# Attention with two heads as 64-row tiles, four-pass scores and maxima of two heads at once

**Profiler page.** One profiled execution on the slowest core, in us unless ns is written; L12 is line 12 of the kernel. 1 busy time (PEld: TensorE's weight loads), 2 busy tenths in 40 slices (PEclk: granted clock), 3 DMA queues, 4 the chain that ended last, 5 costly groups with the idle time before them and its releaser, 6 DMA issues. The chain is left out here.

```text
span 2344.0 us, 30848 instructions
## 1 busy us (share of the span) xinstructions
PE 2069.7 (88%) x9074; PEld 1221.3 (52%) x9074; DVE 1703.2 (73%) x2256; ACT 1188.4 (51%) x1512; POOL 1295.2 (55%) x851
## 2 busy tenths in 40 slices
PE   4999999999999999999997899999488887877757
PEld 2555555555555545454554688887343433433346
DVE  5787878787787877777785354443279998989965
ACT  3757566666666666666663222322446455462231
POOL 1666666666665656566666232222067768595652
PEclk9999999999999999999998899999689999999975
DMA  2210101010101010101011212110333343334311
GB/s 80 86 41 27 40 27 40 27 40 27 40 27 40 27 40 27 45 25 42 27 40 56 81 48 73 58 49 5 118 107 128 135 136 132 129 124 141 122 41 41
DMA packets 49710, 148.82 MB, mean 63 GB/s; under 512 B 6209, under 2 KB 7489, under 8 KB 48257
## 3 DMA queue, kind: packets, MB, share of 16 engines
q1 hardware_dynamic: 49664, 148.27, 18.5%
HBM read 124.92 MB, written 23.33 MB: 63 GB/s over the span
## 5 line engine op out<-in xcount | busy, mean ns | idle before, releaser
L306 POOL TENSOR_TENSOR a_acc<-a_acc,a_e 128x1024 f32<-128x1024 f32 (+3 forms) x256 | 502.8, 1964 | 289.0 <-ACT a_e L373 278.2
L373 ACT ACTIVATE a_e<-a_ps 128x1024 f32<-128x1024 f32 (+3 forms) x384 | 346.1, 919 | 389.0 <-PE a_ps L463 207.4
L1233 POOL TENSOR_TENSOR m_hc<-m_hs,m_cs 128x1024 f32<-128x1024 f32 x128 | 303.1, 2371 | 155.5 <-DVE m_hs L1571 141.5
L478 PE MATMUL a_po<-a_e,a_v 128*64 128x512 f32 (+3 forms) x1536 | 341.6, 556 | 0.3 <-ACT a_e L373 0.3
L462 PE MATMUL a_ps<-a_qa,a_ka 128*128 128x512 f32 (+3 forms) x768 | 319.1, 416 | 7.7 <-DVE a_xl L524 4.4
L552 DVE TENSOR_REDUCE a_part<-a_pm 128x1 f32<-128x512 f32 (+3 forms) x512 | 286.1, 585 | 43.1 <-PE a_pm L437 20.3
L1571 DVE TENSOR_TENSOR_SCAN m_hs<-m_pa,m_px 128x1024 f32<-128x1024 f32 x128 | 292.9, 2288 | 32.6 <-issue 18.4
L437 PE MATMUL a_pm<-a_ka,a_qa 128*128 128x512 f32 (+3 forms) x768 | 285.5, 424 | 28.0 <-DVE a_part L552 14.2
L463 PE MATMUL a_ps<-a_qb,a_kb 128*128 128x512 f32 (+3 forms) x768 | 284.6, 371 | 0.0
L1262 ACT ACTIVATE m_pa<-m_dt,m_av 128x1024 f32<-128x1024 f32 x128 | 143.2, 1119 | 263.9 <-DVE m_hs L1571 263.7
L1456 PE MATMUL m_py<-m_hc,m_idf 128*128 128x512 f32 x512 | 254.1, 621 | 7.1 <-POOL m_hc L1233 6.8
(11 more groups left out here) (196 smaller groups left out, 3618.3 us busy)
## 6 DMA issues: line engine op xcount, KB each, us to landing
m_cs<-readout_rows SPq DMA_DIRECT2D x128, 512.0 KB, 3.6
a_xb<-in_xT SPq DMA_DIRECT2D x33, 512.0 KB, 4.0
attended<-a_ots SPq DMA_DIRECT2D x64, 256.0 KB, 2.1
f_ot<-attended SPq DMA_DIRECT2D x8, 2048.0 KB, 7.9
a_w<-in_wpk SPq DMA_DIRECT2D x33, 257.0 KB, 2.7
a_e<-in_xT SPq DMA_DIRECT2D x4, 512.0 KB, 8.7
f_xt<-in_x_tok SPq DMA_DIRECT2D x8, 256.0 KB, 7.7
f_raw<-in_w_hid SPq DMA_DIRECT2D x2, 1024.0 KB, 8.2
```

Of the source, the lines that this page charges most:

```text
L306: pool.tensor_tensor(acc[:, c, :, lo:BANK], before[:, :, lo:BANK], e[:, slot, :, lo:BANK], ALU.add).then_inc(add_done, 1)
L373: act.activation(e[:, slot, :, lo:BANK], ps[:, s, :, lo:BANK], ACT.Exp).then_inc(s_free, 1)
L478: m = pe.matmul(po[h * DK:(h + 1) * DK, lo:BANK], v[:, slot, j, h * DK:(h + 1) * DK], e[:, exp_no(0, c, j) % ESLOTS, h, lo:BANK], start=(j ...
L1233: pool.tensor_tensor(hc[:, s % HC, :], hs[:, s % HS, :], cs[:, s % CS, :], ALU.mult).then_inc(hc_done, 1)
```

**Timings so far.**

| what | us |
| --- | --- |
| median of the runs | 2345.5 |
| the profiled execution | 2346.03 |
| its span in the trace | 2344.0 |
| TensorE busy (PE) | 2069.7 (88%) |
| VectorE busy (DVE) | 1703.2 (73%) |
| GpSimd busy (POOL) | 1295.2 (55%) |
| ScalarE busy (ACT) | 1188.4 (51%) |

**Task.**

```python
b, n, _ = x.shape                       # 4, 1024, 128
h, dk, dv = 16, 64, 64
q = (x @ Wq + bq).reshape(b, n, h, dk).transpose(0, 2, 1, 3)
k = (x @ Wk + bk).reshape(b, n, h, dk).transpose(0, 2, 1, 3)
v = (x @ Wv + bv).reshape(b, n, h, dv).transpose(0, 2, 1, 3)
scores = jnp.einsum('bhqd,bhkd->bhqk', q / jnp.sqrt(jnp.float32(dk)), k)
# top: queries and keys of the first half see each other; bottom: causal
scores = jnp.where(half_causal_allowed(n), scores, -jnp.inf)
attn = jax.nn.softmax(scores, axis=-1)
out = jnp.einsum('bhqk,bhkd->bhqd', attn, v)
x = layernorm(x + out.transpose(0, 2, 1, 3).reshape(b, n, h * dv) @ Wo)
# then: gated feed-forward, a Mamba layer, a ternary feed-forward
```

**Change tried.** The two heads of a pair lie in rows 0 to 63 and 64 to 127 of the same tiles (qh, ql, kh, kl), and every matmul of scores and maxima takes 64 rows of one head. A score is four passes a head: high by high, high by rest, rest by high, ones by maximum. A maximum takes both heads at once, in two PSUM banks, and is reduced by one instruction. The additive mask is two passes of 64 rows a head. Scores of a step are of both heads, two key tiles follow one another, and the list of steps is new. Sums go to the projections' PSUM tile; ScalarE forms exp(-ln) of them, and VectorE makes a Newton step of two instructions instead of the reciprocal.

```diff
-        score 0 0 0, max 1 4, score 0 0 1
-        score 0 1 0, max 1 5, max 1 6, max 1 7, score 0 1 1, max 1 8, max 1 9, unit 0, sum -1, max 1 10, max 1 11, pv 0 0, pv 0 1
-        score 0 2 0, max 1 12, max 1 13, score 0 2 1, max 1 14, max 1 15, fold, invert -1 0
-        score 0 3 0, score 0 3 1, turn 1, unit 1, pv 0 2, pv 0 3, drain 0
-        score 1 0 0, score 1 0 1
-        score 1 1 0, invert -1 1, scale -1, score 1 1 1, max 0 0, max 0 1, unit 2, sum 0
-        score 1 2 0, max 0 2, max 0 3, score 1 2 1, pv 1 0
-        score 1 3 0, score 1 3 1
-        score 1 4 0, max 0 4, max 0 5, unit 3, score 1 4 1
-        score 1 5 0, max 0 6, max 0 7, pv 1 1, pv 1 2, invert 0 0, pv 1 3, values 0, turn 0, max 1 0, pv 1 4, score 1 5 1
-        score 1 6 0, score 1 6 1, values 1, pv 1 5, max 1 1, max 1 2
-        score 1 7 0, score 1 7 1, pv 1 6, split, invert 0 1, scale 0, pv 1 7, drain 1, max 1 3
+        max 1 6, score 0 0, score 0 1, max 1 7, pv -1 6, pv -1 7, drain -1, fold, unit 0, turn 1
+        score 0 2, score 0 3, unit 1, pv 0 0, pv 0 1, sum -1
+        max 0 0, score 1 0, score 1 1, max 0 1, pv 0 2, pv 0 3, drain 0, invert -1, unit 2
+        max 0 2, score 1 2, score 1 3, max 0 3, unit 3, pv 1 0, pv 1 1, scale -1
+        turn 0, score 1 4, max 1 0, score 1 5, max 1 1, pv 1 2, pv 1 3, sum 0
+        max 1 2, score 1 6, score 1 7, pv 1 4, pv 1 5, max 1 3, split, invert 0, values 0, max 1 4, values 1, max 1 5, scale 0
...
-        unit 0, unit 1, max 0 0, max 0 1, unit 2, max 0 2, max 0 3, unit 3, max 0 4, max 0 5
-        values 0, max 0 6, max 0 7, turn 0, values 1, max 1 0, max 1 1, max 1 2, max 1 3
+        unit 0, unit 1, max 0 0, unit 2, max 0 1, unit 3, max 0 2, max 0 3, values 0, turn 0, max 1 0, values 1
+        max 1 1, max 1 2, max 1 3, max 1 4, max 1 5
     """) + [("stage", b) for b in range(1, BATCH)]
-    END = read("sum -1, invert -1 0, invert -1 1, scale -1")
+    END = read("pv -1 6, pv -1 7, drain -1, sum -1, invert -1, scale -1")
...
-        qa = sb("a_qa", [P, 2, 2, CTX], F32R)
-        ka = sb("a_ka", [P, 2, 2, CTX], F32R)
-        qb = sb("a_qb", [P, 2, 2, CTX], F32R)
-        kb = sb("a_kb", [P, 2, 2, CTX], F32R)
+        qh = sb("a_qh", [P, 2, CTX], F32R)
+        ql = sb("a_ql", [P, 2, CTX], F32R)
+        kh = sb("a_kh", [P, 2, CTX], F32R)
+        kl = sb("a_kl", [P, 2, CTX], F32R)
+        mx = sb("a_mx", [P, CTX], F32R)
+        onr = sb("a_onr", [P, P], F32R)
...
+                act.activation((qh if query else kh)[:, slot, cols], pj[:, :], ACT.Identity,
+                               bias=w[:, slot, at:at + 1]).then_inc(pj_hi, 1)
...
+            def reciprocals(g, c):
+                n = sum_no(g, c)
+                act.wait_ge(pj_done, sum_turn(g, c) + 1)
+                act.activation(inv[:, :], pj[:, :], ACT.Ln).then_inc(logged, 1)
+                act.wait_ge(logged, 2 * n + 1)
+                act.activation(inv[:, :], inv[:, :], ACT.Exp, scale=-1.0).then_inc(logged, 1)
...
+            act.preload_act_table_set("natural_log_exp_and_others")
...
+            def hide(dst, mask):
+                for part in range(2):
+                    for h, rows in enumerate(HEAD):
+                        m = pe.matmul(dst[:, h, :], mkb[rows, part, :], mkb[rows, 2 + 2 * mask + part, :],
+                                      start=False, stop=part == 1)
+                return m
...
+            def score_max(g, slot, at, c, n):
+                t, k = (n // 2, n % 2) if c else (n, 0)
                 if n == 0:
-                    pe.wait_ge(pj_free, JOBS * g + (UNITS if c else 2) + 1)
-                pe.wait_ge(mx_free, turn + 1)
+                    pe.wait_ge(pj_hi, UNITS * g + (UNITS if c else 2))
+                if positive(at):
+                    pe.wait_ge(mx_free, at)
                 width = P * (t + 1) if k else BANK
-                q = qa[:, slot, h, c * BANK + t * P:c * BANK + (t + 1) * P]
-                m = pe.matmul(pm[:, turn_slot(c, n), 0:width], q, ka[:, slot, h, k * BANK:k * BANK + width],
-                              start=True, stop=k == 0)
+                for h, rows in enumerate(HEAD):
+                    m = pe.matmul(pm[:, h, 0:width], qh[rows, slot, c * BANK + t * P:c * BANK + (t + 1) * P],
+                                  kh[rows, slot, k * BANK:k * BANK + width], start=True, stop=k == 0)
                 if k:
-                    m = pe.matmul(pm[:, turn_slot(c, n), width - P:width], idb[:, :], mkb[:, 0, :],
-                                  start=False, stop=True)
+                    m = hide(pm[:, :, width - P:width], 0)
                 m.then_inc(mx_done, 1)
...
+            def score(g, slot, c, j):
                 lo = first_lo(c, j)
-                at = score_slot(g, (c, j))
-                if h == 0:
-                    pe.wait_ge(s_free, score_turn(g, (c, j)) + 1)
-                    if j == 0:
-                        pe.wait_ge(mx_free, max_turn(g if c else g - 1, "turn", c) + 1 + 2)
-                dst = ps[:, at, h, lo:BANK]
+                n = exp_no(g, c, j)
+                at = exp_no(0, c, j) % 2
+                if positive(n - 1):
+                    pe.wait_ge(s_free, n - 1)
+                if j == 0:
+                    if c:
+                        pe.wait_ge(mx_free, turn(is_max, g, "turn", 1) + 1)
+                    else:
+                        pe.wait_ge(mx_free, turn(is_max, g - 1, "turn", 0) + 1)
+                        pe.wait_ge(pj_free, turn(is_job, g - 1, "unit", UNITS - 1) + 1)
                 keys = slice(j * P, (j + 1) * P)
                 queries = slice(c * BANK + lo, (c + 1) * BANK)
                 diag = c == 1 and j >= 4
-                pe.matmul(dst, ka[:, slot, h, keys], qa[:, slot, h, queries], start=True, stop=False)
-                m = pe.matmul(dst, kb[:, slot, h, keys], qb[:, slot, h, queries], start=False, stop=not diag)
+                for h, rows in enumerate(HEAD):
+                    pe.matmul(ps[:, at, h, lo:BANK], kh[rows, slot, keys], qh[rows, slot, queries], start=True, stop=False)
+                for h, rows in enumerate(HEAD):
+                    pe.matmul(ps[:, at, h, lo:BANK], kh[rows, slot, keys], ql[rows, slot, queries], start=False, stop=False)
+                for h, rows in enumerate(HEAD):
+                    pe.matmul(ps[:, at, h, lo:BANK], kl[rows, slot, keys], qh[rows, slot, queries], start=False, stop=False)
+                for h, rows in enumerate(HEAD):
+                    m = pe.matmul(ps[:, at, h, lo:BANK], onr[rows, :], mx[rows, queries], start=False, stop=not diag)
                 if diag:
-                    m = pe.matmul(ps[:, at, h, lo:lo + P], idb[:, :], mkb[:, 1, :], start=False, stop=True)
-                if h == 1:
-                    m.then_inc(s_done, 1)
+                    m = hide(ps[:, at, :, lo:lo + P], 1)
+                m.then_inc(s_done, 1)
...
-                pe.wait_ge(add_done, (ADDS * g if c < 0 else adds_with(g, 0, 3)) + ESLOTS)
+                pe.wait_ge(pj_free, sum_turn(g, c))
+                pe.wait_ge(add_done, add_no(g, c, NT - 1 if c else 3) + 1)
                 for h in range(2):
-                    m = pe.matmul(ps[h * DK:(h + 1) * DK, score_slot(g, what), 0, :], ones[:, :],
-                                  acc[:, c % 2, h, :], start=True, stop=True)
-                m.then_inc(s_done, 1)
+                    m = pe.matmul(pj[h * DK:(h + 1) * DK, :], ones[:, :], acc[:, c, h, :], start=True, stop=True)
+                m.then_inc(pj_done, 1)
...
+                hi, lo = (qh, ql) if query else (kh, kl)
+                dve.wait_ge(pj_hi, UNITS * g + n + 1)
+                dve.scalar_tensor_tensor(lo[:, slot, cols], pj[:, :], w[:, slot, at:at + 1], hi[:, slot, cols].bitcast(F32),
+                                         ALU.add, ALU.subtract).then_inc(pj_free, 1)
...
+                dst = part[:, k, t, :] if c else nmc[:, 0, :, t]
+                dve.wait_ge(mx_done, at + 1)
+                dve.tensor_reduce(dst, pm[:, :, 0:width], AX.X, ALU.max, negate=True).then_inc(mx_free, 1)
...
+            def invert(g, c):
+                n = sum_no(g, c)
+                dve.wait_ge(logged, 2 * n + 2)
+                dve.tensor_tensor(pj[:, :], pj[:, :], inv[:, :], ALU.mult).then_inc(refined, 1)
+                if positive(n - 1):
+                    dve.wait_ge(scaled, n - 1)
+                dve.wait_ge(refined, n + 1)
+                dve.scalar_tensor_tensor(rs[:, c, :], pj[:, :], 2.0, inv[:, :], ALU.subtract, ALU.mult).then_inc(pj_free, 1)
```

More of the change, by code:

```diff
@@ L89, in ahead, with listed, is_job, is_max @@
             kind == "max" and (at[0] == 0 or at[1] < EARLY))
-    def pair_steps(first, last):
-        return [s for s in read(PAIR) if not (last and ahead(*s)) and not (first and s[1:2] == (-1,))]
+    MID = read(PAIR)
+    FIRST = [s for s in MID if s[1:2] != (-1,)]
+    LAST = [s for s in MID if not ahead(*s)]
     START = read("""
```

(197 more changed lines are left out.)

59 lines of the change are left out of this document (19 added, 40 removed).

**After the run.** Change in run time: +4.2%.

The changed kernel takes 2443.41 us (median of four runs, 2439.09 to 2452.5) against 2344.97 us (median of four runs before): ratio 1.0424, 95% interval 1.0394 to 1.0455. It is 98 us slower.

The account below looks back on a forecast made before the run. TensorE was taken to bound the attention stage (389.57 of 400 us busy); gains of 0.4, 1 and 1 us a pair against a 1.5 us wait were summed as 1.4 us a pair, 45 us in all: 2300 us, between 2225 and 2400.

Parts of the forecast that it names:

- row tiles run side by side: Attention scores: four passes on two 64-row tiles cost the same as two on the whole array for each head.
- The strongest way to the other side: Scores: row tiles don't overlap or weight loads don't hide; up to 9 us more a pair, about 2550 us; slower 0.29.
- a gain of 0.4 us a pair from passes: TensorE in attention: net of the maxima's passes, about 5.7 to 3.7 us a pair, less about 1.6 us for short tiles.
- 1 us from switches and semaphore points: Attention stage: fewer switches and semaphore points save 1 us a pair.
- the 1.6 us charged for narrow key tiles and doubled mask passes: TensorE: weight loads, 0.10 to 0.11 us apart, come twice per pass, costing about 1.6 us more a pair.
- a gain of 1 us a pair from fewer waits: TensorE in attention: less VectorE work is worth at most its time not busy, 10.4 of 400 us, some 1 us a pair.
- VectorE's work lies off the path: Attention: work taken from VectorE and ScalarE is off the path: reciprocals (115.5 us in 640), duplicated evictions (93.0 us, one form).
- 1.5 us for one maximum: After the second values step: a max takes both banks of its PSUM tile, so the maximum waits about 1.5 us for VectorE.
- 30.4 us a pair would fall to about 20: VectorE in attention: its busy time falls from 30.4 to about 20 us a pair.
- 1.4 us and 45 us: Attention stage, sum of the terms: about 37 us a pair, 1.4 less than about 38.1, 45 us in all.

**Why the prediction was wrong.**

The forecast was 2300 us, between 2225 and 2400, faster with a chance of 0.64; the kernel took 2443.41 us against 2344.97. All of the difference lies in the attention stage: from the last eviction of weighed values to the end both kernels take 1071 us.

**The main cause.** TensorE runs a fixed list of steps, and in the new list it stands still for VectorE 208.3 us in 1252, about 6.8 us in each of the pairs, where such waits took about 0.6 us a pair before (18.2 us in 1162). Three kinds make 198 of the 208 us. The first is the wait for the Newton step on the sums, the two VectorE instructions that replace the reciprocal: 63.9 and 26.4 us at its two places. They read the projections' only PSUM tile, and in VectorE's list they stand behind a maximum whose matmul comes late. The second is the wait for a maximum's reduce, which alone frees the maxima's only PSUM tile: 47.7 and 12.6 us. The third, 47.3 us, is the wait for the fold, the minimum of the two halves' maxima. With the first and third mended, and nothing else of the change (the two Newton instructions earlier in the list, the fold as a reduce with one input), the kernel took 2275.08 us, 168 us less and 3% faster than the kernel before. Moving the Newton instructions alone took it to 2333.4 us, 110 less; the fold alone to 2415.0, 28 less. With maxima spread out in the list as well, so that other steps stand between them, it took 2250.04 us.

**The account.** Over the length from the first to the last eviction of weighed values (1206.6 us before, 1309.6 after): TensorE's matmuls take 108 us less at the full clock (1176 against 1068, the latter from the kernel of 2275.08 us, which has the same matmuls and a clock of 0.99); they take 24 us more than that in the changed kernel, where the clock is lower (1092); and its time without work grew by 187 us (31 to 218). That is -108 + 24 + 187 = 103 us; the first eviction comes 4 us earlier than before, which leaves the 99 us by which the two spans differ. The split is an estimate from busy shares between 98 and 1150 us, good to some 10 us.

**Right: row tiles run side by side.** Passes of both heads on 64-row tiles start every 0.23 us at 512 columns, as one on the whole array did. The strongest way to the other side that was named, tiles that don't overlap, did not happen. The side came out as that rival had it, for another reason.

**Right in direction, too small: the passes.** The forecast was a gain of 0.4 us a pair from passes and 1 us from switches and semaphore points. Measured are 108 us in 32 pairs, 3.4 us a pair. The term that was mis-sized most is the 1.6 us charged for narrow key tiles and doubled mask passes, on the ground that weight loads come twice per pass. The loads of two row tiles don't queue up: pairs of loads follow one another 0.11 us apart, as single ones did. The key tiles of 256 and 128 columns, mask passes included, take 0.57 and 0.70 us (624.44 to 625.01 to 625.71) for both heads, 1.27 us together, where they took 0.75 and 0.63 us, 1.38 together, on the whole array.

**Wrong: the waits.** This is the step that failed. The sum had a gain of 1 us a pair from fewer waits, on the ground that VectorE's work lies off the path, and against it 1.5 us for one maximum: 0.5 us more waiting in all. Measured are 187 us in 32 pairs, 5.8 us more a pair. VectorE's load was taken as the measure: 30.4 us a pair would fall to about 20, so TensorE would wait less. The load did fall, to 22.6, and TensorE's time without work rose sevenfold. For the Newton step and the maxima, what sets the wait is the place in the list: how much stands between a step and the one that needs its PSUM tile free, on VectorE too. The waits for maxima were foreseen in kind and nearly in size: 1.5 us, against 2.0 measured in a pair (60.3 us in 30 pairs), though not right behind the second values step, where the next maximum did not wait, but at the one after it (1.11 us). For the Newton step the sum had no term, as the reciprocal was read as work off TensorE's path; it cost 3.0 us a pair (2.12 and 0.88). The fold had no term either. In the kernel before it was a reduce with one input (the row below), and with two inputs in SBUF it takes 1.9 us, which cost TensorE 1.6 us a pair.

```profile
L557 DVE TENSOR_REDUCE a_nmc<-a_part 128x8 f32<-128x16 f32 x28 | 4.8, 170 | 1.0
```

**Wrong: the addition.** The terms as stated, 0.4, 1 and 1 us gained against 1.5 us lost, make 0.9 us a pair or 29 us, which gives about 2316 us; the forecast took 1.4 us and 45 us. The slip is small beside the waits.

**Missed: the clock.** The granted clock was taken as 1.00 as before. In the changed kernel it dips for single stretches and is 0.98 from 98 to 1150 us; it is 0.94 with the fold mended alone, 0.99 with the Newton step moved, with the fold mended as well or not, and 1.00 with the maxima spread out too. It is back to full only when most waits are gone, and not step by step. How much of each gain is clock can be told only by this account of busy times; no run here holds the clock fixed.

**What to carry to other kernels.**

When a change rewrites the order in which all engines walk, the engine that bounds is read twice: its passes, and for each of its single-buffered tiles the steps between the one that fills it and the one that needs it free, on every engine of the chain, with what stands ahead of them in that engine's order. A falling load on the other engines says nothing of this. Work moved off a busy engine paid here only once what now released TensorE stood early enough in VectorE's own order.

**What the runs showed of the hardware that was not expected.**

**A small VectorE instruction with two inputs in SBUF is held until the GpSimd addition ends.** The fold (8 elements a partition) in all pairs of the changed kernel, with minimum, median and maximum in ns, then one of them and the addition beside it:

```profile
L556 DVE TENSOR_TENSOR a_nmc<-a_part x32: 1546/1878/1982, 49.7 to 1348.4; 128x8 f32<-128x8 f32 x32
...
597.68 1.86 DVE L556 TENSOR_TENSOR a_nmc<-a_part 128x8 f32<-128x8 f32 x1
...
597.16 2.36 POOL L297 TENSOR_TENSOR a_acc<-a_e 128x1024 f32<-128x1024 f32 x1 [6.79 <-ACT a_e L354]
```

It ends 0.02 us after the addition (599.54 and 599.52), and in all 32 pairs it ends 0.01 to 0.03 us after one. The later it starts in the addition, the shorter it is: 1.98 us when it starts 0.39 us into it, 1.55 us at 0.83. So the form alone doesn't set its length. As a reduce with one input, the same minimum takes 0.17 to 0.18 us, although an addition runs beside it every time there too. The Trainium skill, SBUF — State Buffer, section SBUF: two separate sides, states that VectorE and GpSimd share a pair of ports under an exclusive lock, and that a VectorE instruction with two SBUF inputs blocks against a GpSimd one that reads SBUF; the trace agrees. The Newton step's instructions have one of their inputs in PSUM, and take 0.69 or 0.70 us every time.

**The granted clock fell in a stage where TensorE's longest wait was 2.3 us.** Windows of 5 us of the changed kernel (busy time and count of TensorE, its weight loads, VectorE, ScalarE and GpSimd, then the granted clock, DMA share and GB/s), and score passes in the last of them:

```profile
750.00:755.00 5.00, 2.88 (x22) 1.60 (x18) 2.22 (x4) 0.00 (x0) 4.48 (x7) 1.00 0.00 0
755.00:760.00 5.00, 3.59 (x20) 2.64 (x20) 3.24 (x4) 0.00 (x0) 0.03 (x1) 0.58 0.17 59
760.00:765.00 5.00, 5.00 (x35) 3.43 (x31) 2.64 (x3) 2.63 (x3) 0.71 (x1) 0.74 0.42 151
...
760.33 0.63 PE L462 MATMUL a_ps<-a_ql,a_kh 64*128 64x512 f32 x2
760.76 0.63 PE L464 MATMUL a_ps<-a_qh,a_kl 64*128 64x512 f32 x2
```

Around 757 us it is at 1.2 GHz, after the 2.12 us wait and a stretch of maxima and values, and score passes then start 0.43 us apart until about 762, where they start 0.23 us apart at the full clock. The same point of the pair before (710 to 720 us) passed at 1.00, so not every pair pays. With the fold's wait gone and the Newton step's left, dips were more frequent: 39 of the 210 stretches of 5 us from 98 to 1148 us lie below 0.99, against 16 in the changed kernel, and that kernel's busy time grew by 28 us for the same matmuls. Why fewer waits brought more dips there is open. With the Newton step moved alone there are 11 such stretches, with both waits gone 9, and with the maxima spread out as well none, so the dips do not belong to the 64-row tiles.
